# Attention scores from two float32r parts on two halves of the partitions, instead of three bfloat16 parts on all of them

## The chip, the cores and the metric

One NeuronCore of a Trainium2 chip runs the whole program. The metric is the device time of one execution in microseconds (us), the median of several runs. Where a profile is read, it is that of one execution.

The engines are named as in the profile: PE is TensorE (PEld its weight loads), DVE is VectorE, ACT is ScalarE, POOL is GpSimd, and SP issues most DMAs.

## The reference, cut to what matters

The input has 16 batches of 512 rows with 256 columns, and a context of 64 rows per batch. There are 16 heads of 16 columns. Causal self-attention and cross-attention are added, projected and put on the residual; a second part (router, 15 experts of which two are taken per row, a convolution) follows and is not touched by the change.

```python
q = _heads(x @ Wq + bq)
k = _heads(x @ Wk + bk)
att = jnp.einsum('bhqd,bhkd->bhqk', q, k) * scale
att = jnp.where(causal[None, None], att, -jnp.inf)
y = jnp.einsum('bhqk,bhkd->bhqd', jax.nn.softmax(att, axis=-1), v)
qc = _heads(x @ Wcq + bcq)
kc = _heads(cross_input @ Wck + bck)
attc = jnp.einsum('bhqd,bhkd->bhqk', qc, kc) * scale
y = y + jnp.einsum('bhqk,bhkd->bhqd', jax.nn.softmax(attc, axis=-1), vc)
```

## The kernel before, in words

**Parts and stack.** PE multiplies bfloat16 numbers here, so every query and key (q, cq, k, ck) is split into three bfloat16 parts. A score is then the sum of six products of parts, which one matmul forms: the `stack` of a head holds 6 x 16 = 96 rows of the right parts on the partitions (queries in its first 1024 columns, self and cross, keys in the next 576). `projected` (ACT, L857 and L866) takes the projections from PSUM into `q32` and rounds the high part; DVE subtracts it (`subtract_part`, L1228), ACT rounds the middle part (`middle_part`, L873), POOL subtracts again (`low_parts`, L758). SP writes the parts to `qk_scratch` in DRAM and reads them back into the stack by seven DMAs for each pair of heads.

**Maxima first.** The softmax needs each row's maximum before the exponentials. PE forms all scores once with the queries on the output partitions (`max_unit`, L1499 the causal mask as a matmul of `ident_b` with `tri`, L1502 self, L1495 cross); DVE takes the negated maxima from PSUM (L1288, `nmax`). POOL splits the maxima into three bfloat16 parts, PE turns them (L1415), DVE copies them (L1292), and SP writes them as rows 96 to 98 of the stack, against rows of ones on the key side.

**Scores second.** PE forms the scores again with the keys on the output partitions, 99 rows deep (`score_unit`, L1465); ACT takes the exponential (L929), POOL sets the masked part to zero (L746), and PE multiplies with the values: `pv_cross` (L1511) and `pv_self` (L1529). These write 64 and 32 output columns at a time, two or four side by side. Their sums are turned back by PE (L1439) and divided on DVE (L1303, L1305).

**Order.** A batch is worked on in two halves of eight heads (c = 0 and 1). Each half begins with the four projections (L1452 to L1455, which are float32r already) with six maxima units between them, and then has 24 slots, one score unit each: X (cross, two heads), A (the first key tile), B (the second and fourth) and C (the third, two heads). Beside each slot stand the maxima units of the other half and, from tables (`PREV_UNITS`, `CUR_UNITS`, `NEXT_UNITS`), the work of the batch before and of the batch after. All engines run these fixed lists in order. PE writes scores to a ring of three PSUM banks that ACT empties (`scalar_bank`) and maxima to a ring of three that DVE empties (`vector_bank`); `claim_s` and `claim_v` wait until the unit three places back is emptied.

Of the 16 batches, the first and last bodies lack the work of a batch before or after; one body of the loop takes 68 us, and the experts and the combination follow from about 1118 us on.

## Time and profile before

| what | value |
|---|---|
| median of 3 runs | 1546.53 us (1541.81 to 1547.79) |
| the profiled execution | 1541.58 us |
| its span, first to last instruction | 1539.5 us |
| PE busy | 1426.0 us, 93% of the span |
| DVE, ACT, POOL busy | 1150.7, 896.6, 901.0 us |
| mean granted TensorE clock | 0.989 |

A busy PE is counted from modelled ends of matmuls, which overlap; how long PE is taken by one matmul is better read from the distance between the starts of neighbours in the timeline. The profiled execution is 5 us below the median of the runs.

### The profile page before, as it was taken

Reading aid. Unit: us, or ns where it says so; the run is one execution under the profiler, and the core shown is the slowest. Engines: PE = TensorE matmul, PEld = TensorE weight load, DVE = VectorE, ACT = ScalarE, POOL = GpSimd, SP = SyncE. Lnnn points to the kernel's source line nnn. Section 1 sums busy time; section 2 is a strip of 40 time slices with the busy share of each in tenths; the row PEclk is TensorE's granted clock in tenths of the full one; section 3 lists DMA queues with packets and bytes.
Section 4 is the critical chain, followed back from the end, with each engine's and each line's share of the span. In section 5 each row is a group of like instructions: output and inputs, shape, how many; then the busy total and the mean of one; then the engine's idle time right before and its main releaser. Section 6 shows DMA issues by size and latency. Waiting matters only on the chain.

```text
span 1539.5 us, 36199 instructions
## 1 busy us (share of the span) xinstructions
PE 1426.0 (93%) x11288; PEld 950.0 (62%) x11288; DVE 1150.7 (75%) x3026; ACT 896.6 (58%) x1907; POOL 901.0 (59%) x1643
## 2 busy tenths in 40 slices
PE   4899999999999999999999999999979898889997
PEld 3456556656665665556655655665446787778675
DVE  6787887878788787877888787878644555665687
ACT  3466676666667666666667666666724555555211
POOL 4245566574756666475666657575654554665683
PEclk8999999999999999999999999999999999999999
DMA  6745544545464554545455464545644575444695
GB/s 175 200 131 138 150 146 135 178 131 157 136 179 136 147 174 134 165 135 157 141 162 156 123 192 125 159 137 162 194 154 149 171 223 163 146 145 150 222 334 186
DMA packets 184123, 250.01 MB, mean 162 GB/s; under 512 B 32024, under 2 KB 134560, under 8 KB 183936
## 3 DMA queue, kind: packets, MB, share of 16 engines
q1 hardware_dynamic: 149680, 185.60, 42.6%
q0 software_dynamic: 13008, 36.65, 6.7%
q10 hardware_dynamic: 21248, 25.46, 4.9%
q8 instruction: 94, 1.54, 0.4%
q14 instruction: 93, 0.76, 0.2%
HBM read 150.06 MB, written 95.97 MB: 160 GB/s over the span
## 4 chain that ended last, share of the span: by engine, by line
PE 63%; DVE 18%; ACT 11%; issue 5%; DMA 1%; POOL 1%; SPq 0%; another core or an unknown queue 0%; DVEq 0%; ACTq 0%; POOLq 0%
PE vector_bank L2025 8%; PE pv_self L1529 8%; DVE nmax L1288 8%; PE scalar_bank L1465 7%; PE vector_bank L1502 5%; PE vector_bank L1575 4%; PE vector_bank L1439 3%; PE vector_bank L1499 3%; ACT q L857 3%; PE scalar_bank L1452 2%; PE scalar_bank L1453 2%; PE scalar_bank L1455 2%; ACT parts L866 2%; PE vector_bank L2359 2%; ACT parts L873 2%
## 5 line engine op out<-in xcount | busy, mean ns | idle before, releaser
L1288 DVE TENSOR_REDUCE nmax<-vector_bank 128x1 f32<-128x384 f32 (+4 forms) x832 | 511.7, 640 | 74.2 <-PE vector_bank L1502 69.5
L929 ACT ACTIVATE pt<-scalar_bank 128x512 f32<-128x512 f32 x640 | 362.7, 605 | 175.7 <-PE scalar_bank L1465 165.9
L746 POOL TENSOR_SCALAR_AFFINE_SELECT pt<-pt 128x256 f32<-128x256 f32 (+1 forms) x640 | 222.5, 362 | 206.0 <-ACT pt L929 184.0
L1465 PE MATMUL scalar_bank<-stack 99*64 99x512 bf16 (+4 forms) x1280 | 284.4, 319 | 2.3 <-ACT pt L929 1.0
L1502 PE MATMUL vector_bank<-stack 96*128 96x128 bf16 (+3 forms) x1024 | 244.1, 301 | 0.0
L1854 POOL DMA_INDIRECT rows<-pt x143 | 138.8, 970 | 121.4 <-DVE pt L1983 69.4
L1499 PE MATMUL vector_bank<-tri,ident_b 128*128 128x128 bf16 (+2 forms) x704 | 175.5, 249 | 21.5 <-DMA stack<-qk_scratch 10.5
L1529 PE MATMUL pv_self<-pt,vst 128*32 128x512 f32 (+3 forms) x2048 | 161.0, 438 | 0.1
L705 POOL DMA_INDIRECT rows<-xn,slot x128 | 132.8, 1037 | 44.2 <-issue 26.3
L1499 PEld LDWEIGHTS vector_bank<-tri,ident_b 128*128 128x128 bf16 x704 | 66.9, 97 | 145.0 <-DVE nmax L1288 60.0
L2025 PE MATMUL vector_bank<-pt 128*128 128x128 f32 x1144 | 152.2, 277 | 2.2 <-DVE pt L1953 2.2
L758 POOL TENSOR_TENSOR parts<-q,parts 128x1600 bf16<-128x1600 f32 x30 | 96.9, 3231 | 80.8 <-ACT parts L873 80.4
L2025 PEld LDWEIGHTS vector_bank<-pt 128*128 128x128 f32 x1144 | 140.0, 193 | 2.7 <-ACT pt L1868 2.6
L1465 PEld LDWEIGHTS scalar_bank<-stack 99*128 99x128 bf16 (+1 forms) x1280 | 101.5, 100 | 63.8 <-ACT pt L929 23.5
L857 ACT ACTIVATE q<-scalar_bank,bias 128x512 f32<-128x512 f32 (+1 forms) x128 | 75.4, 589 | 85.7 <-PE scalar_bank L1455 69.9
L1502 PEld LDWEIGHTS vector_bank<-stack 96*128 96x128 bf16 x1024 | 95.8, 99 | 28.7 <-issue 0.5
L1529 PEld LDWEIGHTS pv_self<-pt,vst 128*32 128x32 f32 x2048 | 52.5, 109 | 83.8 <-issue 60.6
L1977 DVE TENSOR_TENSOR pt<-pt,vector_bank 128x128 f32<-128x128 f32 x143 | 40.5, 283 | 73.2 <-ACT pt L1875 63.1
L1228 DVE TENSOR_TENSOR q<-q,parts 128x512 f32<-128x512 f32 (+1 forms) x128 | 82.1, 649 | 14.2 <-ACT parts L866 12.2
L1452 PE MATMUL scalar_bank<-xnT,w_qk 128*128 128x512 f32 x192 | 86.5, 450 | 2.4 <-DVE xnT_low L1073 2.4
L1883 ACT ACTIVATE pt<-pt 128x256 f32<-128x256 f32 x143 | 85.9, 601 | 0.1
L929 ACT ACTIVATE ct<-scalar_bank 128x512 f32<-128x512 f32 x128 | 71.9, 590 | 22.6 <-PE scalar_bank L1465 20.5
(320 smaller groups left out, 2864.6 us busy)
## 6 DMA issues: line engine op xcount, KB each, us to landing
qk_scratch<-parts SPq DMA_DIRECT2D x31, 1200.0 KB, 4.5
stack<-qk_scratch SPq DMA_DIRECT2D x120, 192.0 KB, 2.9
pt<-rows SPq DMA_DIRECT2D x143, 132.0 KB
stack<-qk_scratch SPq DMA_DIRECT2D x248, 72.0 KB, 2.5
stack<-qk_scratch SPq DMA_DIRECT2D x124, 128.0 KB, 3.0
stack<-qk_scratch SPq DMA_DIRECT2D x240, 36.0 KB, 2.1
pt<-rows SPq DMA_DIRECT2D x8, 1024.0 KB, 8.3
stack<-rows SPq DMA_DIRECT2D x8, 1024.0 KB, 11.5
```

The lines of the kernel that those rows point to most:

```text
L705: pool.indirect_dma_start(out=rows[:, :], out_offset=bass.IndirectOffsetOnAxis(ap=slot[:, i:i + 1], axis=0), in_=src[:, i % QT, :], in_off ...
L746: pool.affine_select(out=v, in_=v, compare_op=ALU.is_ge, fill=0.0, base=0, pattern=pat, channel_multiplier=-1).then_inc(masked, 1)
L857: act.activation(q32[:, cols], bank(kind, b, ("proj", c, i))[:, 0:cols.stop - cols.start], ACT.Identity, bias=bias[:, 2 * i + c:2 * i + c ...
L929: act.activation(dst, bank(kind, b, ("st", c, k))[:, :], ACT.Exp, scale=SCALE).then_inc(scalar_drained, 1)
L1288: dve.tensor_reduce(dst, src, axis=AX, op=ALU.max, negate=True).then_inc(vector_drained, 1)
L1452: pe.matmul(ps[:, :], wq[n][:, k, c, :], xnT[:, k, :], start=(k == 0), stop=False)
L1465: return pe.matmul(out, stack[c][0:rows, head, key0:key0 + nk], stack[c][0:rows, head, q0:q0 + nq], start=True, stop=True, **kw)
L1499: pe.matmul(ps[:, 0:n * w].rearrange("p (h t) -> p h t", t=w)[:, :, qt * P:w], ident_b[:, :], tri[:, 0:n, :], start=True, stop=False, skip ...
L1502: last = pe.matmul(ps[:, i * w:(i + 1) * w], stack[c][0:STACK, h0 + i, qt * P:(qt + 1) * P], stack[c][0:STACK, h0 + i, K0:K0 + w], start=F ...
L1529: last = pe.matmul(pv_self[32 * j:32 * j + 32, kt * P:T], vst[:, c and 1 + b % 2, kt, at:at + 32], src, start=(kt == KT_ORDER[0]), stop=(k ...
L1854: pool.indirect_dma_start(out=self.rows[:, :], out_offset=bass.IndirectOffsetOnAxis(ap=self.xg[r][:, self.C:self.C + 1].bitcast(U32), axis=0),
L2025: last = pe.matmul(psGU[q][:, m * P:(m + 1) * P], self.staged[q][:, c, m, :], self.xT[q][:, c, :], start=(c == 0), stop=(c == KC - 1))
```

## The change

The queries and keys are split into two float32r parts instead of three bfloat16 ones, so a score needs three products (high x high, low x high, high x low): 3 x 16 = 48 rows, 50 with two rows of maxima. Two heads fit on the partitions now, one from partition 0 on and one from partition 64 on (`stacked`). Score units and maxima units are therefore formed in pairs, whose matmuls alternate between the two halves and write to two banks (`score_pair`, `max_pair`). A slot pair has its masks first, then the products of the maxima, then the scores, then everything else of the two slots. A cross unit of the scores now has 128 output columns, half of them zeros, and adds two heads in one bank; a cross unit of the maxima has all four query tiles of two heads. There are 28 maxima units in a half of a batch instead of 26. `subtract_part` and `middle_part` are gone from the loop, the low part is one subtraction on POOL, `q32` lies where the low part goes, the maxima have two parts, and a pair of heads is read back by four DMAs. The rows of ones and zeros are set once at the start by DVE and POOL (`stack_constants`).

```diff
-    ALLC = 3 * T + TC
-    Q0, CQ0, K0, KC0 = 0, T, 2 * T, 3 * T
-    STACK, MROWS = 6 * D, 3
+    Q0, CQ0, K0, KC0 = 0, T, 2 * T, 3 * T + TC
+    ALLC = KC0 + TC
+    ROWC = ALLC + TC
+    STACK, MROWS, HALF = 3 * D, 2, P // 2
...
-    GROUP = [("X", 0), ("X", 1), ("A", 0), ("B", 0), ("A", 1), ("B", 1), ("C", 0),
-             ("A", 2), ("B", 2), ("A", 3), ("B", 3), ("C", 2)]
+    GROUP = [("X", 0), ("X", 1), ("A", 0), ("A", 2), ("A", 1), ("A", 3), ("B", 0), ("B", 2), ("B", 1), ("B", 3),
+             ("C", 0), ("C", 2)]
...
-        for qt in range(QT):
-            n = {0: 4, 1: 2, 2: 1, 3: 1}[qt]
-            MAXU += [("self", qt, h, n) for h in range(HEAD_GROUP * g, HEAD_GROUP * (g + 1), n)]
-        MAXU += [("cross", qt, HEAD_GROUP * g, HEAD_GROUP) for qt in range(0, QT, 2)]
+        for qt, n in ((0, 2), (1, 2), (2, 1), (3, 1)):
+            MAXU += [("self", qt, HEAD_GROUP * g + 2 * a + e, n) for e in range(0, 2, n) for a in range(2)]
+        MAXU += [("cross", 0, HEAD_GROUP * g + 2 * a, 2) for a in range(2)]
...
+        units = iter(range(SM_PRE, NSM, 2))
+        for k in range(0, NST, 2):
+            if k != without:
+                u = next(units)
+                out[k] += [u, u + 1]
-    BESIDE = [spread(5), spread(6)]
+    BESIDE = [spread(0), spread(8)]
...
+        if k % 2:
+            return []
-        for table, on in ((PREV_UNITS, prev), (CUR_UNITS, cur), (NEXT_UNITS, nxt)):
-            if on and (c, k) in table:
-                out.append(table[c, k])
+        for at in ((c, k), (c, k + 1)):
+            for table, on in ((PREV_UNITS, prev), (CUR_UNITS, cur), (NEXT_UNITS, nxt)):
+                if on and at in table:
+                    out.append(table[at])
...
-    scr = nc.dram_tensor("qk_scratch", (KC, 3, P, ALLC), BF16, kind="Internal").ap()
+    scr = nc.dram_tensor("qk_scratch", (KC, 2, P, ALLC), F32, kind="Internal").ap()
...
+            wq_all, wq_low_all, wv, wv_low, xnT, xnT_low, stack_all, parts = [
+                    ("stack", [P, KC, HEAD_GROUP, ROWC]), ("parts", [P, 2, ALLC]))]
...
-        q32 = sb("q32", [P, ALLC])
-        parts = sb("parts", [P, 3, ALLC], BF16)
-        stack_all = sb("stack", [P, KC, HU, ALLC], BF16)
+        q32 = parts[:, 1, :].bitcast(F32)
...
-            return 16 * 7 * (n - pair % 2)
+            return 16 * 4 * n
+        def stacked(c, h, rows):
+            at = HALF * (h // 2 % 2)
+            return stack[c][at:at + rows, h // HEAD_GROUP * 2 + h % 2, :]
...
+        def stack_constants(eng, c, done):
+            at_once = c == 0
+            eng.memset(stack[c][:, :, ALLC:ROWC].bitcast(F32), 0.0).then_inc(done, 1)
+            for i, at in enumerate((HALF // 2, HALF + HALF // 2)):
+                rows = stack[c][at:at + HALF // 2, :, :].bitcast(F32)
+                for j, (cols, value) in enumerate(((slice(K0, K0 + T), 1.0), (slice(K0 + T, KC0), 0.0), (slice(KC0, ALLC), 1.0))):
+                    if not at_once:
+                        eng.wait_ge(done, 7 + 3 * i + j)
+                    eng.memset(rows[:, :, cols], value).then_inc(done, 1)
...
+            def query_side(c, pair):
+                rows = scr[c].rearrange("s (d h) t -> (s d) h t", h=HU)
+                at, j = HALF * (pair % 2), pair // 2 * 2
+                for to, n in ((0, 2), (2, 1)):
+                    sp.dma_start(stack[c][at + to * D:at + (to + n) * D, j:j + 2, 0:K0].bitcast(F32),
+                                 rows[0:n * D, 2 * pair:2 * pair + 2, 0:K0]).then_inc(stack_in[c][pair], 16)
...
+                for to, n in ((0, 1), (1, 2)):
+                    sp.dma_start(stack[c][at + to * D:at + (to + n) * D, j:j + 2, K0:ALLC].bitcast(F32),
+                                 rows[0:n * D, 2 * pair:2 * pair + 2, K0:ALLC]).then_inc(stack_in[c][pair], 16)
...
-            pool.memset(one_rows[1], PAIR_OF_ONES).then_inc(setup_pool, 1)
-            pool.wait_ge(setup_pool, 7)
+            stack_constants(pool, 1, setup_pool)
...
+                high, low = (mparts[g][:, :, i, :, :] for i in range(MROWS))
+                pool.tensor_copy(high, src).then_inc(msplit_step, 1)
+                pool.wait_ge(msplit_step, n)
+                pool.tensor_tensor(low, src, high.bitcast(F32), ALU.subtract).then_inc(msplit_done, 1)
...
-                pool.wait_ge(m_ready, 4 * SPLIT.upto(kind, b, c))
-                pool.tensor_tensor(parts[:, 2, :], q32[:, :], parts[:, 1, :], ALU.subtract).then_inc(split_done, 1)
+                pool.wait_ge(h_ready, 4 * SPLIT.upto(kind, b, c))
+                pool.tensor_tensor(parts[:, 1, :], q32[:, :], parts[:, 0, :].bitcast(F32), ALU.subtract).then_inc(split_done, 1)
...
                     if i == (2 if kind == "pro" else 0) and n > 1:
                         act.wait_ge(scr_written, 16 * (n - 1))
+                    act.activation(q32[:, cols], bank(kind, b, ("proj", c, i))[:, 0:cols.stop - cols.start], ACT.Identity,
+                                   bias=bias[:, 2 * i + c:2 * i + c + 1]).then_inc(scalar_drained, 1)
...
-                    if i in (1, 2):
-                        middle_part(kind, b, c, i - 1)
-            def middle_part(kind, b, c, i):
-                act.wait_ge(r_ready, 4 * SPLIT.upto(kind, b, c) - 3 + i)
-                act.activation(parts[:, 1, COLS[i]], q32[:, COLS[i]], ACT.Copy).then_inc(m_ready, 1)
...
-            dve.memset(one_rows[0], PAIR_OF_ONES).then_inc(stack_ones, 1)
+            stack_constants(dve, 0, stack_ones)
+            dve.memset(parts[:, :, K0 + T:KC0].bitcast(F32), 0.0).then_inc(stack_ones, 1)
...
-                        if nxt:
-                            subtract_part(kind, b, c, i)
-                        if kind == "pro" and i > 0:
-                            low_part(kind, b, c, i - 1)
+                        if kind == "pro":
+                            low_part(kind, b, c, i)
...
+            def score_pair(kind, b, c, k):
+                g, units = k // len(GROUP), [GROUP[(k + i) % len(GROUP)] for i in range(2)]
+                what = units[0][0]
+                banks = [claim_s(kind, b, ("st", c, k + i)) for i in range(2)]
+                def mm(out, head, key0, q0, nq, start=True, stop=True):
+                    of = stacked(c, HEAD_GROUP * g + head, rows)
+                    return pe.matmul(out, of[:, key0:key0 + P], of[:, q0:q0 + nq], start=start, stop=stop)
+                last = [None, None]
+                for step in range({"X": 2, "A": 1, "B": 2, "C": 2}[what]):
+                    for i, (_, j) in enumerate(units):
+                        ps = banks[i]
+                        if what == "X":
+                            last[i] = mm(ps[:, :], 2 * j + step, KC0 - step * TC, CQ0, T, start=(step == 0), stop=(step == 1))
+                        elif what == "A":
+                            last[i] = mm(ps[:, :], j, K0, Q0, T)
+                        elif what == "B":
+                            at, n = ((0, 3), (3, 1))[step]
+                            last[i] = mm(ps[:, at * P:(at + n) * P], j, K0 + (1 if step == 0 else 3) * P, Q0 + (T - n * P), n * P)
+                        else:
+                            last[i] = mm(ps[:, step * 2 * P:(step + 1) * 2 * P], j + step, K0 + 2 * P, Q0 + 2 * P, 2 * P)
+                for ins in last:
+                    ins.then_inc(scalar_filled, 1)
+            def mask_maxima(kind, b, c, k):
+                banks = []
+                for i in range(2):
+                    what, qt, _, n = MAXU[k + i]
+                    ps = claim_v(kind, b, ("sm", c, k + i))
+                    banks.append(ps)
+                    if what == "self":
+                        w = (qt + 1) * P
+                        pe.matmul(ps[:, 0:n * w].rearrange("p (h t) -> p h t", t=w)[:, :, qt * P:w], ident_b[:, :],
+                                  tri[:, 0:n, :], start=True, stop=False, skip_group_check=True)
+                return banks
+            def max_pair(kind, b, c, k, banks):
+                what, qt, _, n = MAXU[k]
+                last = [None, None]
+                steps = [(q, e) for q in range(QT) for e in range(n)] if what == "cross" else [(qt, e) for e in range(n)]
+                for at, (q, e) in enumerate(steps):
+                    for i in range(2):
+                        of = stacked(c, MAXU[k + i][2] + e, STACK)
+                        if what == "cross":
+                            last[i] = pe.matmul(banks[i][:, at * TC:(at + 1) * TC], of[:, CQ0 + q * P:CQ0 + (q + 1) * P], of[:, KC0:ALLC],
+                                                start=True, stop=True)
+                        else:
+                            w = (qt + 1) * P
+                            last[i] = pe.matmul(banks[i][:, e * w:(e + 1) * w], of[:, Q0 + q * P:Q0 + (q + 1) * P], of[:, K0:K0 + w],
+                                                start=False, stop=(e == n - 1), skip_group_check=True)
+                for ins in last:
+                    ins.then_inc(vector_filled, 1)
...
+            def side_by_side(kind, b, c, k):
+                maxima = [name for name in besides(kind, c, k) if name[0] == "sm"][::2]
+                scores = PARTS[kind][1]
+                if scores and k == len(GROUP):
+                    pe.wait_ge(m_in[c][1], 16 * HEAD_GROUP * (b + 1))
+                for n, (_, of, u) in enumerate(maxima):
+                    max_pair(kind, b, of, u, mask_maxima(kind, b, of, u))
+                if scores:
+                    score_pair(kind, b, c, k)
...
-                for k in range(NST):
+                for k in range(0, NST, 2):
+                    side_by_side(kind, b, c, k)
                     if cur:
-                        narrow_products(kind, b, c, k)
...
-                    beside(kind, b, c, k)
+                    for name in besides(kind, c, k):
+                        if name[0] != "sm":
+                            other_unit(kind, b, c, k, name)
...
-                            for k in (2 * i, 2 * i + 1):
-                                max_unit(kind, b, 1 - c, k)
+                            max_pair(kind, b, 1 - c, 2 * i, mask_maxima(kind, b, 1 - c, 2 * i))
```

The tables that place the other work are shifted by a few slots; what that does is shown by the order on the engines. PE, in the second half of a batch (c = 1), between the two runs of value products that are left over from the first half. Before, where L1499 are masks, L1502 and L1495 maxima, L1465 scores, L1439 turned sums and L1529 value products:

```order
L1465 MATMUL scalar_bank<-stack 128x512
L1499 MATMUL vector_bank<-tri,ident_b 128x128
L1502 MATMUL vector_bank<-stack 128x512
L1465 MATMUL scalar_bank<-stack 128x384
L1465 MATMUL scalar_bank<-stack 128x128
L1499 MATMUL vector_bank<-tri,ident_b 128x128
L1502 MATMUL vector_bank<-stack 128x512
L1465 MATMUL scalar_bank<-stack 128x256 x2
L1495 MATMUL vector_bank<-stack 128x64 x8
L1439 MATMUL vector_bank<-ident,usum 128x128 x4
L1465 MATMUL scalar_bank<-stack 128x512
L1529 MATMUL pv_self<-pt,vst 32x128 x4
```

The same place after, where L1489 are masks, L1506 and L1502 maxima, L1457 scores, L1405 turned maxima and L1533 value products:

```order
L1405 MATMUL vector_bank<-ident,mparts 64x128
L1489 MATMUL vector_bank<-tri,ident_b 128x128 x2
L1506 MATMUL vector_bank<-stack 128x512 x2
L1457 MATMUL scalar_bank<-stack 128x512 x2
L1502 MATMUL vector_bank<-stack 128x64 x16
L1457 MATMUL scalar_bank<-stack 128x384 x2
L1457 MATMUL scalar_bank<-stack 128x128 x2
L1533 MATMUL pv_self<-pt,vst 32x128 x4
L1533 MATMUL pv_self<-pt,vst 32x256 x4
L1429 MATMUL vector_bank<-ident,usum 128x128 x4
```

Maxima and scores alternate by pairs now, and each run of them stands between matmuls that use all rows (masks, L1429) or 32 columns (L1533).

PE at the end of the projections and the first slots of a second half, before:

```order
L1455 MATMUL scalar_bank<-xnT_low,w_qk 128x512 x2
L1499 MATMUL vector_bank<-tri,ident_b 128x128
L1502 MATMUL vector_bank<-stack 128x384
L1499 MATMUL vector_bank<-tri,ident_b 128x128
L1502 MATMUL vector_bank<-stack 128x384
L1446 MATMUL scalar_bank<-ctxT,w_ck 128x64
L1465 MATMUL scalar_bank<-stack 64x512 x4
L1511 MATMUL pv_cross<-ct,vcst 64x512 x2
L1499 MATMUL vector_bank<-tri,ident_b 128x128
L1502 MATMUL vector_bank<-stack 128x384
```

And after:

```order
L1445 MATMUL scalar_bank<-xnT_low,w_qk 128x512 x2
L1489 MATMUL vector_bank<-tri,ident_b 128x128 x2
L1506 MATMUL vector_bank<-stack 128x384 x2
L1436 MATMUL scalar_bank<-ctxT,w_ck 128x64
L1489 MATMUL vector_bank<-tri,ident_b 128x128 x2
L1506 MATMUL vector_bank<-stack 128x384 x2
L1457 MATMUL scalar_bank<-stack 128x512 x4
L1515 MATMUL pv_cross<-ct,vcst 64x512 x2
L1489 MATMUL vector_bank<-tri,ident_b 128x128 x2
L1506 MATMUL vector_bank<-stack 128x512 x2
```

The first cross scores follow a pair of maxima now, and the cross value products come between two kinds of matmuls that differ from them.

DVE in the projections of a second half, before:

```order
L1288 TENSOR_REDUCE nmax<-vector_bank 128x4
L1288 TENSOR_REDUCE nmax<-vector_bank 128x2
L1228 TENSOR_TENSOR q<-q,parts 128x512
L1288 TENSOR_REDUCE nmax<-vector_bank 128x2
L1288 TENSOR_REDUCE nmax<-vector_bank 128x1
L1228 TENSOR_TENSOR q<-q,parts 128x512
L1288 TENSOR_REDUCE nmax<-vector_bank 128x1 x2
L1228 TENSOR_TENSOR q<-q,parts 128x512
L1228 TENSOR_TENSOR q<-q,parts 128x64
L1045 BN_STATS stats<-xt 128x6
```

And after, where L1281 takes the maxima and L1043 belongs to the next batch:

```order
L1281 TENSOR_REDUCE nmax<-vector_bank 128x2 x4
L1281 TENSOR_REDUCE nmax<-vector_bank 128x1 x2
L1043 BN_STATS stats<-xt 128x6
L1281 TENSOR_REDUCE nmax<-vector_bank 128x1 x2
L1148 TENSOR_TENSOR place<-place,m 128x64
```

The subtractions are gone, and the first query tile takes two reductions of two heads where it took one of four.

## Rows read from the trace of the kernel before

**Rows 1.** Busy time by engine in one body of the loop (count in brackets)

```profile
295.26:363.20 67.94, 65.49 (x574) 40.74 (x578) 55.72 (x152) 45.57 (x91) 42.55 (x87) 1.00 0.52 152
```

**Rows 2.** What PE waited for in that body: total us, times, longest

```profile
PE vector_bank L1566 <- DVE nmax L1288: 0.6, 1, 0.6
...
PE vector_bank L1439 <- DVE nmax L1288: 0.2, 1, 0.2
```

**Rows 3.** Timeline of PE, slots of that body: start us, length us

```profile
297.12 0.38 PE L1502 MATMUL vector_bank<-stack 96*128 96x512 bf16 x1
297.33 0.38 PE L1465 MATMUL scalar_bank<-stack 99*128 99x384 bf16 x2
297.55 0.22 PE L1499 MATMUL vector_bank<-tri,ident_b 128*128 128x128 bf16 x1
...
297.83 0.38 PE L1465 MATMUL scalar_bank<-stack 99*128 99x256 bf16 x2
298.05 0.40 PE L1495 MATMUL vector_bank<-stack 96*128 96x64 bf16 x8
298.29 0.65 PE L1439 MATMUL vector_bank<-ident,usum 128*128 128x128 f32 x4
298.77 0.38 PE L1465 MATMUL scalar_bank<-stack 99*128 99x512 bf16 x1
299.08 0.86 PE L1529 MATMUL pv_self<-pt,vst 128*32 128x128 f32 x16
299.87 0.39 PE L1465 MATMUL scalar_bank<-stack 99*128 99x384 bf16 x2
```

**Rows 4.** Timeline of PE, cross scores and cross value products

```profile
306.64 0.62 PE L1465 MATMUL scalar_bank<-stack 99*64 99x512 bf16 x4
307.10 1.03 PE L1511 MATMUL pv_cross<-ct,vcst 128*64 128x512 f32 x4
308.06 0.23 PE L1499 MATMUL vector_bank<-tri,ident_b 128*128 128x128 bf16 x1
```

**Rows 5.** Timeline of PE, the projections, whose numbers are float32r

```profile
325.04 0.39 PE L1453 MATMUL scalar_bank<-xnT,w_qk_low 128*128 128x512 f32 x1
325.27 0.40 PE L1452 MATMUL scalar_bank<-xnT,w_qk 128*128 128x512 f32 x1
```

**Rows 6.** Timeline of PE, values of the next batch, float32r too

```profile
300.33 0.48 PE L1403 MATMUL vector_bank<-w_v,xnT 128*128 128x256 f32 x2
300.65 0.40 PE L1403 MATMUL vector_bank<-w_v_low,xnT 128*128 128x256 f32 x2
300.89 0.40 PE L1403 MATMUL vector_bank<-w_v,xnT_low 128*128 128x256 f32 x2
```

**Rows 7.** Timeline of PE in the experts, float32 with 128 columns

```profile
1262.12 0.39 PE L2025 MATMUL vector_bank<-pt 128*128 128x128 f32 x2
1262.35 0.60 PE L2033 MATMUL pv_cross<-stack,pt 128*128 x2
```

**Rows 8.** Weight loads in that body: busy us, mean ns

```profile
L1502 PEld LDWEIGHTS vector_bank<-stack 96*128 96x128 bf16 x64 | 5.9, 98 | 1.8
L1453 PEld LDWEIGHTS scalar_bank<-xnT,w_qk_low 128*128 128x128 f32 x12 | 2.3, 190 | 0.3
```

**Rows 9.** Timeline of PE at the start

```profile
11.34 0.42 PE L1432 MATMUL scalar_bank<-ident,ctile 128*128 128x128 f32 x1
11.69 0.27 PE L1369 MATMUL vector_bank<-ident,pt 8*128 8x8 f32 x1
```

**Rows 10.** DVE's groups by line in that body: busy us, mean ns

```profile
L1288 DVE TENSOR_REDUCE nmax<-vector_bank 128x1 f32<-128x512 f32 x17 | 11.5, 684 | 3.8 <-PE vector_bank L1502 3.8
L1288 DVE TENSOR_REDUCE nmax<-vector_bank 128x1 f32<-128x384 f32 x16 | 8.5, 549 | 0.2
L1228 DVE TENSOR_TENSOR q<-q,parts 128x512 f32<-128x512 f32 x6 | 4.9, 809 | 0.1
```

**Rows 11.** Timeline of DVE at the start

```profile
1.34 1.98 DVE L999 MEMSET stack<- 32x2304 int32 x1 [1.34 <-PEq L2429]
```

281 lines of the change are left out of this document (98 added, 183 removed).

## The prediction

> **What bounds the kernel now.** I read the busy time of the stages first, then one body of the attention loop: what PE waited for in it, and PE's timeline. One body, which is one batch, takes 67.94 us, and PE is busy in 65.49 of them, DVE in 55.72, ACT in 45.57, POOL in 42.55 [rows 1]. PE's waits that the profile names are five and make 2.2 us, nearly all for a maximum on DVE [rows 2]. So 16 batches are bound by the list of instructions on PE, with DVE close behind, and I price the change there. The stage of the experts behind is not touched. Since the lengths in the timeline overlap, a price is the distance from one start to the next.
>
> **What goes from PE.** With bfloat16, a score or maximum of 512 columns takes 0.21 to 0.22 us (297.12 to 297.33), 384 and 128 columns together 0.22 (297.33 to 297.55), two of 256 0.22, eight of 64 0.24 [rows 3], and a cross score unit pair, whose 64-column halves run side by side, 0.46 [rows 4]. Per batch that is 16 A, 16 B and 8 C units at 0.22 (8.8 us), four X pairs (1.84), 16 maxima of 512 (3.52), 16 of 384 at three quarters of 0.22 (2.64), eight of two 256 and four of four 128 (2.64), and eight cross maxima (1.92): 21.4 us. The masks stay in sum.
>
> **What comes.** A step is now a pair of float32r matmuls, one on each half of the rows. If the two run side by side as the cross scores and cross value products do by columns [rows 4], a step costs what one float32r matmul costs: 0.23 us at 512 columns [rows 5], 0.12 at 256 (two in 0.24) [rows 6], about 0.175 between them at 384. For 128 and 64 columns the loop shows no float32r. The nearest row is float32 with 128 columns and a weight load for each matmul, 0.115 each [rows 7]. A float32 load is slow here: its record is 190 ns where bfloat16's is 98 [rows 8], and where it cannot hide behind a long matmul it shows: the first pair of the value matmuls takes 0.32 instead of 0.24, 0.08 more [rows 6]. Another 0.03 of it lie behind the small matmul in front, one of eight in 0.24 [rows 3], so a load is about 0.11. I take 0.115 for both narrow forms. The lower bound is 0.06 and 0.03, as with bfloat16; the upper one 0.23, two loads in turn. The steps of a batch are 24 of 512 columns (5.52), 16 of 384 (2.8), 16 of 256 (1.92), 16 of 128 (1.84) and 32 of 64 (3.68): 15.8 us. PE gains 5.6 us per batch. The cross maxima alone lose 1.8 of it: 32 steps at 0.115 for what took 1.92.
>
> **What the alternation costs.** When the matmuls change their form, PE stops: the score at 298.77 has 512 columns and takes 0.22, yet the 32-column value products behind it start 0.31 later [rows 3], 0.09 for the change. The trace of before has no matmul pair on row halves, so whether a change between all rows and half the rows stops PE is the unknown. The one hint is at the start: a small transposition on eight rows begins 0.35 us after one on all rows [rows 9], where four transpositions take 0.48 [rows 3], 0.12 each, and at most twice that at half the clock; 0.11 is left over, though it may also wait for DVE there. I take 0.09 for every change. Counted over the lists of one batch, PE changes its form 25 times now and 73 times after: the masks, transpositions and float32r projections use all rows, the scores and maxima half of them, the value products 32 or 64 columns. 48 more changes at 0.09 are 4.3 us. Behind a stop the first load cannot hide either: 29 entries into the row halves at 0.11 are 3.2 us. Together 7.5 us, more than the 5.6 gained: 1.9 us more per batch, 30 us in 16. The bounds of this term are 0 and 7.5; I stay at the upper end because the change by columns is measured and the hint by rows agrees.
>
> This is the Trainium skill's rule that speaks against the change: TensorEngine Tiling, Key Properties, says that changing the tiling mode, unlike changing the tile, drains TensorE. The trace agrees for columns, 0.09 us; by the rule the sum is the one above, without it PE would be 4 us per batch ahead.
>
> **The other engines.** DVE loses six wide subtractions at 0.81 [rows 10] and two narrow ones, about 5.3 us; it gains four reductions, since the first query tile takes two of 256 columns instead of one of 512. From 684 ns at 512 and 549 at 384 [rows 10] one of 256 is about 414 ns, so 0.14 more each, 0.6 in all. ACT loses the middle parts and POOL half of the splitting of maxima. None of this is on PE's list: it comes in only by PE's waits. If DVE is never late, 2.2 us per batch go [rows 2]. On the other side units are claimed in pairs from a ring of three banks, so the second of a pair waits for the one emptied two places back. A pair of 512-column maxima takes DVE 1.37 us, PE's slot with masks, two stops, a load and two steps about 0.9; DVE was as far behind before (a little over 1 us for two slots of PE). I allow up to 1 us more per batch for eight such pairs, and take zero between. On SP a pair of heads is read by four DMAs instead of seven, and the first pair of a half can be read only after slot 10 instead of 6; the second was at slot 11 already and its use is half a batch later, so the read stays hidden behind some 15 us of slots. Cover gone, it would be SP's four issues on the path. The write of the parts grows by a third and was under the same cover.
>
> **Start.** DVE sets 2304 columns in 1.98 us before it can take the first statistics [rows 11]; after, about 5500, some 2.7 us more, and POOL as many ahead of the first root. The split of the first projections loses two steps on the other hand. I take 1 us, bounds 0 and 3.
>
> **The sum.** 1541.6 us of the profiled execution, plus 30, plus 1, is 1573. The runs' median is 5 us above the profiled one, so 1578, 2.0% slower. Its own range by the waits and the start is 1540 to 1600.
>
> **Rivals.**
> *Row halves change freely* (faster). If PE doesn't stop between all rows and row halves, the 4.3 us go, and about half of the exposed loads, 1.6, as they hide behind masks. The batch is then 4.0 us shorter, 64 in all: 1483. For it: a form on 99 rows follows one on 128 without any stop [rows 3]; against it: the columns and the start. It decides from 0.05 us per change down: 48 x 0.05 + 3.2 is the gain.
> *The halves take turns* (much slower). If the two loads queue, every step takes at least 0.23: 0.055 more in 16 steps, 0.11 in 16, 0.115 in 48, 8.2 us a batch and 130 in all, 1708; with the second load of each entry 1760. If the loads overlap but the matmuls don't, the wide steps double, 10.2 us a batch, 1742. For it: no row shows two matmuls of different rows. Against it: column forms start side by side, float32 too [rows 4].
> The skill's page TensorE: Matmul & The Clock Gate, Part 3, says that a weight load overlaps running matmuls when its row group differs, and that matmuls on different row groups start about 4 ns apart. No run here shows that yet; it speaks for the sum and against the turns.
> *DVE's relief pays* (no change). If the waits for DVE vanish, 2.2 us a batch or 35 us come back: 1543.
>
> **Chances.** The forecast 0.53, no change by DVE's relief 0.14, free row halves 0.13, turns 0.20. A measurement of this kernel can tell about 0.5% from no change, 8 us. Faster: the free halves, half of the relief case and a small tail, 0.22; the same: the other half of it and the forecast's lower edge, 0.12; slower 0.66. The range for 8 in 10 reaches from 1485, at the free halves, to 1700, just under the turns; it leaves out half of the first and nearly all of the second.
>
> **What would show it.** After, in one batch: the two matmuls of a pair start within some 10 ns of each other and the next pair 0.23 us later at 512 columns; 16 cross maxima take 0.9 us; a mask is followed by its maxima 0.2 us after its end rather than at once; PE's waits for DVE are no longer than 2.2 us; a batch takes 69 to 71 us. The forecast is wrong if masks and maxima follow without a stop, if pairs start 0.2 us apart, or if the wait for DVE changes by more than 2 us a batch.

## The result, and the profile after

The changed kernel takes 1778.72 us (median of 9 runs, 1772.85 to 1782.99) against 1544.02 (10 runs): a ratio of 1.1523, 95% interval 1.1494 to 1.1552. That is 235 us or 15% slower, where 2% and at most 1700 us were forecast. The profiled execution has a span of 1784.2 us. Of the 245 us between the two profiled executions 230 lie in the attention loop, 12 in the start and 3 in the stage of the experts. Of the runs below, three of the four of e1 (with the profiled one) and the profiled one of e2 are more than 1.5% above the fastest of their kernel and count as slow, so what is read from these two profiles is approximate.

The windows view gives the same eleven bodies of the loop, the second to the twelfth, first of before, then of after (us; busy time by engine; granted clock, the first of the last three numbers):

```profile
215.18:964.08 748.90, 722.30 (x6270) 449.27 (x6271) 612.90 (x1662) 501.35 (x991) 468.51 (x957) 1.00 0.52 151
```

```profile
257.17:1171.00 913.83, 839.90 (x6315) 513.16 (x6314) 611.56 (x1618) 468.22 (x903) 451.45 (x870) 0.91 0.59 138
```

A body takes 83.08 us instead of 68.08, 15.0 more. DVE, ACT and POOL do no more than before. Two things differ: PE is idle for 6.7 us of a body instead of 2.4, and the granted clock is 0.91 instead of 1.00. The waits of PE in one body (total us, times, longest), where [rows 2] had 2.2 us in all:

```profile
PE vector_bank L1489 <- DVE nmax L1281: 3.4, 10, 0.7
PE vector_bank L1405 <- DVE xnT_low L1071: 0.7, 1, 0.7
PE vector_bank L1429 <- DVE nmax L1281: 0.7, 2, 0.5
PE vector_bank L1502 <- DVE nmax L1281: 0.6, 1, 0.6
```

With five smaller ones they make 6.6. They stand mostly at the masks (L1489), whose bank DVE has not emptied, with the slot pair's scores behind them. PE's timeline in that body, to be read against [rows 3]:

```profile
353.66 0.28 PE L1489 MATMUL vector_bank<-tri,ident_b 128*128 128x128 bf16 x2
353.88 0.50 PE L1506 MATMUL vector_bank<-stack 48*128 48x512 f32 x2
354.22 0.40 PE L1457 MATMUL scalar_bank<-stack 50*128 50x512 f32 x2
354.55 1.71 PE L1533 MATMUL pv_self<-pt,vst 128*32 128x512 f32 x16
356.19 0.30 PE L1405 MATMUL vector_bank<-ident,mparts 128*64 128x128 f32 x1
357.21 0.23 PE L1489 MATMUL vector_bank<-tri,ident_b 128*128 128x128 bf16 x1 [0.72 <-DVE nmax L1281]
357.81 0.23 PE L1489 MATMUL vector_bank<-tri,ident_b 128*128 128x128 bf16 x1 [0.37 <-DVE nmax L1281]
...
359.34 1.08 PE L1502 MATMUL vector_bank<-stack 48*128 48x64 f32 x16 [0.63 <-DVE nmax L1281]
360.23 0.51 PE L1457 MATMUL scalar_bank<-stack 50*128 50x384 f32 x4
360.67 1.34 PE L1533 MATMUL pv_self<-pt,vst 128*32 128x128 f32 x16
```

Two masks take 0.22 where two in a row need 0.11: the change of form behind them is 0.1. The maxima take 0.34, 0.23 and a load of 0.11. The scores behind them hide their load: 0.23 and the next change. The two matmuls of a pair start 3 ns apart in the trace. The sixteen cross maxima take 0.89. So the steps and stops shown here behave as forecast, and the form changes 73 times a body in the trace, as counted. No wait of PE in the loop names a DMA: the reads of the stack stay hidden, as forecast. At 357 us it is not the list that counts: PE waits 1.1 us for a bank, and the scores wait with it.

DVE just before that, and POOL beside it:

```profile
352.77 0.55 DVE L1281 TENSOR_REDUCE nmax<-vector_bank 128x1 f32<-128x384 f32 x1
353.24 3.05 DVE L1148 TENSOR_TENSOR place<-place,m 128x64 f32<-128x64 f32 x1
356.21 0.36 DVE L1055 BATCH_NORM_AGGREGATE mv<-stats 128x2 f32<-128x6 f32 x4
356.50 0.65 DVE L1281 TENSOR_REDUCE nmax<-vector_bank 128x1 f32<-128x512 f32 x1
```

```profile
352.47 3.74 POOL L771 TENSOR_TENSOR parts<-parts 128x1664 fp32r<-128x1664 f32 x1 [2.26 <-ACT parts L874]
```

An addition of 64 columns takes 3.05 us and ends within 0.1 us of POOL's subtraction, near 356.2; it does so in 14 of the 16 batches. Before, the same addition took 0.21: POOL's subtraction, which then waited for the middle parts too, began 0.5 us after it had ended. That the one stands behind the other is tested below (e1). Last, the granted clock (the number before the last two) through parts of that body:

```profile
353.66:356.19 2.53, 2.53 (x24) 0.83 (x23) 2.53 (x1) 0.24 (x1) 2.53 (x1) 1.00 0.76 229
356.19:360.20 4.01, 2.29 (x27) 1.49 (x24) 3.61 (x15) 2.80 (x6) 2.36 (x7) 1.00 0.34 136
360.97:364.30 3.33, 3.33 (x25) 1.97 (x15) 1.85 (x12) 1.35 (x3) 0.81 (x2) 0.50 0.85 338
364.30:372.00 7.70, 7.11 (x53) 4.86 (x52) 6.30 (x26) 2.84 (x7) 2.79 (x7) 1.00 0.59 147
...
378.30:381.36 3.06, 1.66 (x11) 1.01 (x13) 2.15 (x5) 2.25 (x5) 0.82 (x2) 1.00 0.00 0
381.40:391.60 10.20, 10.20 (x66) 4.87 (x66) 3.26 (x6) 3.26 (x6) 3.57 (x10) 0.50 0.50 90
391.60:402.00 10.40, 10.05 (x74) 6.73 (x66) 5.02 (x12) 4.86 (x9) 7.16 (x9) 1.00 0.61 137
```

The clock is halved, from 2.4 to 1.2 GHz, behind the two stretches with the long waits, 356 to 360 and 378 to 381. The second time it stays so for 10 us, although PE no longer waits: nearly all of its work there is on 48 and 50 rows or on 32 and 64 columns.

Two groups that answer to [rows 8] and [rows 10], the weight loads of the maxima in the whole run and the new reductions of two heads in that body (busy us, mean ns):

```profile
L1506 PEld LDWEIGHTS vector_bank<-stack 48*128 48x128 f32 x1024 | 88.8, 190 | 45.6 <-issue 18.9
```

```profile
L1281 DVE TENSOR_REDUCE nmax<-vector_bank 128x2 f32<-128x256 f32 x8 | 3.0, 413 | 0.1
```

And DVE at the start, to [rows 11]:

```profile
0.93 0.27 DVE L385 MEMSET stack<- 128x256 f32 x1 [0.93 <-PEq L2436]
1.68 2.31 DVE L391 MEMSET stack<- 32x2048 f32 x3 [0.48 <-issue]
4.47 2.31 DVE L391 MEMSET stack<- 32x2048 f32 x3 [0.48 <-issue]
```

Loads and reductions have the price that was forecast (0.19 and 0.41); the settings end at 6.8 us instead of 3.3.

### The profile page after: what moved, and what is told of

Same layout as the page of the kernel before. It is cut to its first block, busy times and chain, and to the rows that moved or that the text cites. A ratio compares the mean times of both kernels' runs of the same rounds, so it can differ in the third digit from the quotient of the medians.

```text
span 1784.2 us, 36018 instructions
## 1 busy us (share of the span) xinstructions
PE 1601.0 (90%) x11352; PEld 1046.9 (59%) x11352; DVE 1145.5 (64%) x2969; ACT 849.4 (48%) x1779; POOL 880.2 (49%) x1521
## 4 chain that ended last, share of the span: by engine, by line
PE 70%; DVE 19%; ACT 5%; issue 4%; SPq 1%; DMA 1%; POOL 1%; another core or an unknown queue 0%; DVEq 0%; ACTq 0%; POOLq 0%
DVE nmax L1281 9%; PE pv_self L1533 9%; PE vector_bank L2032 7%; PE vector_bank L1506 7%; PE vector_bank L1502 5%; PE scalar_bank L1457 4%; PE vector_bank L1489 4%; PE vector_bank L1429 4%; PE vector_bank L1393 4%; PE vector_bank L1579 3%; PE scalar_bank L1442 3%; PE scalar_bank L1443 2%; PE scalar_bank L1445 2%; PE pv_cross L1515 2%; DVE place L1148 2%
## 5 line engine op out<-in xcount | busy, mean ns | idle before, releaser
L1281 DVE TENSOR_REDUCE nmax<-vector_bank 128x1 f32<-128x384 f32 (+4 forms) x896 | 506.8, 607 | 228.1 <-PE vector_bank L1506 169.5
L1489 PE MATMUL vector_bank<-tri,ident_b 128*128 128x128 bf16 (+1 forms) x768 | 157.9, 248 | 73.7 <-DVE nmax L1281 54.8
L1457 PE MATMUL scalar_bank<-stack 50*128 50x512 f32 (+3 forms) x1280 | 197.3, 370 | 8.4 <-ACT ct L930 4.7
L1506 PE MATMUL vector_bank<-stack 48*128 48x128 f32 (+3 forms) x1024 | 188.5, 406 | 0.0
L1533 PE MATMUL pv_self<-pt,vst 128*32 128x512 f32 (+3 forms) x2048 | 185.1, 492 | 0.3
L1489 PEld LDWEIGHTS vector_bank<-tri,ident_b 128*128 128x128 bf16 x768 | 65.1, 99 | 186.5 <-DVE nmax L1281 117.3
L1457 PEld LDWEIGHTS scalar_bank<-stack 50*128 50x128 f32 x1280 | 122.9, 207 | 26.5 <-ACT ct L930 8.9
L771 POOL TENSOR_TENSOR parts<-parts 128x1664 fp32r<-128x1664 f32 x30 | 111.8, 3726 | 50.5 <-ACT parts L874 50.2
L870 ACT ACTIVATE parts<-scalar_bank,bias 128x512 f32<-128x512 f32 (+1 forms) x128 | 75.5, 590 | 115.8 <-PE scalar_bank L1445 89.3
L1506 PEld LDWEIGHTS vector_bank<-stack 48*128 48x128 f32 x1024 | 88.8, 190 | 45.6 <-issue 18.9
L1533 PEld LDWEIGHTS pv_self<-pt,vst 128*32 128x32 f32 x2048 | 57.8, 120 | 98.1 <-issue 88.3
L1429 PE MATMUL vector_bank<-ident,usum 128*128 128x128 f32 x512 | 90.1, 310 | 11.2 <-DVE nmax L1281 10.0
L1502 PEld LDWEIGHTS vector_bank<-stack 48*128 48x128 f32 x1024 | 76.9, 225 | 37.1 <-DVE nmax L1281 29.2
L1502 PE MATMUL vector_bank<-stack 48*128 48x64 f32 x1024 | 84.0, 310 | 12.1 <-DVE nmax L1281 12.1
L1429 PEld LDWEIGHTS vector_bank<-ident,usum 128*128 128x128 f32 x512 | 63.6, 156 | 46.3 <-DVE nmax L1281 30.5
```

Source lines behind the costliest of these rows:

```text
L1281: dve.tensor_reduce(dst, src, axis=AX, op=ALU.max, negate=True).then_inc(vector_drained, 1)
L1429: last = pe.transpose(ps[:, t * P:(t + 1) * P], usum[w, g][:, t * P:(t + 1) * P], ident[:, :])
L1457: return pe.matmul(out, of[:, key0:key0 + P], of[:, q0:q0 + nq], start=start, stop=stop)
L1489: pe.matmul(ps[:, 0:n * w].rearrange("p (h t) -> p h t", t=w)[:, :, qt * P:w], ident_b[:, :], tri[:, 0:n, :], start=True, stop=False, skip ...
L1502: last[i] = pe.matmul(banks[i][:, at * TC:(at + 1) * TC], of[:, CQ0 + q * P:CQ0 + (q + 1) * P], of[:, KC0:ALLC], start=True, stop=True)
L1506: last[i] = pe.matmul(banks[i][:, e * w:(e + 1) * w], of[:, Q0 + q * P:Q0 + (q + 1) * P], of[:, K0:K0 + w], start=False, stop=(e == n - 1) ...
```

## The experiments

The theory after this reading (A): PE stands at masks that claim a bank too early, DVE is late because POOL blocks it and because units come in pairs, and the clock falls behind the waits. Rival B: the changes of form are the larger loss. Rival C: matmuls on half the rows lower the clock by themselves. (A change of form is one between all rows, half of them, and 32 or 64 columns, as in the prediction; "waits" are those of PE.) Bodies below are means of the same eleven; each kernel has four runs, and the median of before is that of the same chip (1542 to 1547 us).

**POOL's subtraction in pieces** (e1):

```diff
-                pool.tensor_tensor(parts[:, 1, :], q32[:, :], parts[:, 0, :].bitcast(F32), ALU.subtract).then_inc(split_done, 1)
+                for i in range(4):
+                    at = slice(i * ALLC // 4, (i + 1) * ALLC // 4)
+                    last = pool.tensor_tensor(parts[:, 1, at], q32[:, at], parts[:, 0, at].bitcast(F32), ALU.subtract)
+                last.then_inc(split_done, 1)
```

> The changed kernel, with POOL's subtraction of the low part in four instructions of a quarter of the columns each instead of one of 3.74 us. Theory A (a DVE addition of 64 columns takes 3.05 us instead of 0.21 because it stands until POOL's one long subtraction ends; DVE is late for the maxima behind it, PE waits and loses its clock): the DVE instruction falls to about 1 us or less, the batch loses 2 to 4 of its 83 us, total 1720 to 1750 us. Rival (that instruction is slow for another reason, or PE's waits have another source): it stays at 3.05 us, or falls without any effect, total 1770 to 1785 us.

Measured: 1736.88 us; three runs lie at 1736 to 1743, the profiled one among them, and one at 1709, at a mean clock of 0.96 instead of 0.94. The addition on DVE falls to 0.37, and the pieces of POOL together take 4.15, from 347.40 on:

```profile
348.17 0.37 DVE L1151 TENSOR_TENSOR place<-place,m 128x64 f32<-128x64 f32 x1
```

```profile
256.11:1136.94 880.83, 817.76 (x6315) 497.33 (x6314) 582.52 (x1618) 468.27 (x903) 458.54 (x936) 0.94 0.61 143
```

A body is 80.08 in this profile, 3.0 shorter, and the clock 0.94. The block on DVE is real. It costs about 42 us by three of the runs and up to 69 by the fourth, clock included. The Trainium skill, SBUF — State Buffer, section on the two separate sides, says that a port pair shared by DVE and GpSimd is locked for a whole instruction, against a DVE operation with two SBUF inputs. The traces of the changed kernel and of e1 agree: the addition ends within 0.1 us of the POOL instruction in front of it, one of 3.74 us or one of 1.06. In e10 below the addition starts at 323.81, 0.04 ahead of POOL's 3.77 us, and takes 0.21: what counts is which of the two starts first.

**Scores first** (e2), with one more pair of changes around each pair of units:

```diff
-                for n, (_, of, u) in enumerate(maxima):
-                    max_pair(kind, b, of, u, mask_maxima(kind, b, of, u))
                 if scores:
                     score_pair(kind, b, c, k)
+                for n, (_, of, u) in enumerate(maxima):
+                    max_pair(kind, b, of, u, mask_maxima(kind, b, of, u))
```

> The changed kernel, with a slot pair's scores ahead of its masks and maxima. PE's changes of form rise from 73 to 98 per batch. Theory A (PE stands at the masks, which claim a bank that DVE has not emptied, and after such waits its clock is halved): waits fall by up to 4.6 us per batch and the half clock costs 5.2 us less, against 25 more changes at 0.095 us (2.4 us) and some 20 more loads that show at 0.11 us (2.2 us): 5 us less per batch, total about 1695 us, mean granted clock 0.97 or more. Rival B (the changes of form are the main loss): slower than the changed kernel, 1820 to 1860 us. Rival C (matmuls on half the rows lose the clock by themselves, whatever PE waits for): the clock stays at 0.92, total 1760 to 1790 us.

Measured: 1845.36 us, ratio 1.1891 (1.1826 to 1.1957); the profiled run is at 1865 us, the other three at 1830 to 1849. **Masks last** (e3) has the scores first too, then the maxima, and adds the masks to them:

```diff
-                    max_pair(kind, b, of, u, mask_maxima(kind, b, of, u))
+                    banks = mask_maxima(kind, b, of, u, masks=False)
+                    max_pair(kind, b, of, u, banks, last_mask=True)
...
+                        last[i] = pe.matmul(banks[i][:, 0:n * w].rearrange("p (h t) -> p h t", t=w)[:, :, qt * P:w], ident_b[:, :],
+                                            tri[:, 0:n, :], start=False, stop=True, skip_group_check=True)
```

> The changed kernel, with the scores of a slot pair first, then the products of its maxima, and the masks last, added to them. The changes of form are 78 per batch instead of 73, so the order is nearly alone what differs. Theory A (waits at the masks, and the half clock that follows them): 4.6 us of waits and 5.2 us of half clock go, 0.5 us of changes come, about 9 us less per batch, total about 1630 us, clock 0.97 or more. Rival B (changes of form are the main loss): 1770 to 1795 us. Rival C (row halves lose the clock by themselves): the waits go but the clock stays near 0.92, about 1710 us.

Measured: 1804.06 us, ratio 1.1649 (1.1598 to 1.1699). The bodies of e2, then of e3, and two of e3's waits in two bodies:

```profile
262.53:1231.08 968.55, 916.71 (x6315) 544.59 (x6314) 609.00 (x1618) 463.69 (x902) 455.14 (x870) 0.86 0.55 130
```

```profile
268.09:1188.25 920.16, 840.89 (x6315) 518.22 (x6314) 610.42 (x1618) 463.46 (x903) 454.90 (x870) 0.91 0.59 137
```

```profile
PE scalar_bank L1457 <- ACT pt L930: 3.7, 8, 0.9
PE vector_bank L1506 <- DVE nmax L1281: 3.1, 9, 0.6
```

In this form theory A fell. In e2 the waits do shrink, from 6.6 to 4.7 us a body, but the clock sinks to 0.86 with 98 changes (over the whole run 0.89 in the profiled execution and 0.90 to 0.91 in the others, against 0.92 to 0.93): waits alone don't explain it. The total of e2 lies in B's range. That of e3 lies in no range; B's, up to 1795 us, is the nearest, with five changes more. In e3 the waits don't shrink (6.9): the scores now come sooner and wait for the banks that ACT empties, and the maxima come behind them. So moving the masks does not mend the change.

**The order without the parts** (b1): the kernel before, with its slots taken in pairs, masks and maxima of both in front, and the tables of the change:

```diff
-            out += [("sm", 1 - c, u) for u in BESIDE[c][k]]
+            out += [("sm", 1 - c, u) for u in BESIDE[c][k] + BESIDE[c][k + 1]]
...
-                for k in range(NST):
-                    if cur:
-                        narrow_products(kind, b, c, k)
+                for k in range(0, NST, 2):
+                    beside(kind, b, c, k, True)
+                    if cur:
+                        narrow_products(kind, b, c, k)
```

> The kernel before, with its three bfloat16 parts on all rows, in the order of the change: slots in pairs, masks and maxima of a pair in front of its scores, the other work moved by the same few slots. It has 25 changes of form per batch, as before. Theory A (order and waits are the larger part): PE's waits for DVE rise from 2.1 to 4 to 7 us per batch and the clock falls, total 1600 to 1690 us. Rival B (the parts on row halves, with their changes of form, are the larger part): within 10 us of before, 1535 to 1555 us, clock 0.98 to 0.99.

Measured: 1598.68 us, ratio 1.0335 (1.0292 to 1.0379).

```profile
221.79:1003.77 781.98, 735.38 (x6228) 441.15 (x6271) 614.88 (x1661) 496.99 (x991) 471.08 (x957) 1.00 0.49 145
```

```profile
PE vector_bank L1504 <- DVE nmax L1293: 2.9, 10, 0.4
PE vector_bank L1444 <- DVE nmax L1293: 1.5, 2, 0.8
```

These are the first of its waits in two bodies, 7.0 us in all, 3.5 a body. The order alone costs 52 us, 3.0 a body, of which 1.8 are idle time of PE (4.2 instead of 2.4). The total is just under A's range, and neither A's 4 us of waits nor its loss of clock came; B's 1555 is far below. The clock stays at 1.00: with all rows at work 3.5 us of waits don't halve it. No kernel here has 6.6 us of them in its loop with all rows at work. The larger part of the loss comes with the parts, or with parts and order together.

**More and fewer rows** (e6, e7). Rows that are zero on the queries' side, between the parts and the maxima, bring the matmuls from 48 and 50 rows to 62 and 64; the other kernel takes the maxima from 34 rows.

```diff
-    STACK, MROWS, HALF = 3 * D, 2, P // 2
+    STACK, MROWS, HALF = P // 2 - 2, 2, P // 2
```

```diff
-                        of = stacked(c, MAXU[k + i][2] + e, STACK)
+                        of = stacked(c, MAXU[k + i][2] + e, 2 * D + 2)
```

> The changed kernel, with rows of zeros put between a head's 48 rows of parts and its two rows of maxima: its maxima units work on 62 rows instead of 48, its score units on 64 instead of 50. Number, columns and order of all matmuls in the loop are the same; the start sets 2 x 4096 columns more. Theory C (the clock follows how much of the array works, so that matmuls on part of the rows lower it): granted clock from 0.92 to 0.96 or more, a batch from 83 us to 78 to 80, total 1700 to 1750 us. Rival A (only PE's waits for DVE lower the clock): clock 0.92, batch 83 us, total 1775 to 1795 us.

> The changed kernel, with the maxima formed from 34 of the 48 rows, which leaves out most of the third product of parts in the maxima (they only scale the exponentials, so they need not be exact). Nothing else changes. Theory C: more stretches at half clock, granted clock 0.90 or less, batch 85 us or more, total 1795 to 1840 us. Rival A: as the changed kernel, clock 0.92, 1770 to 1788 us.

Measured: 1760.24 us, ratio 1.1415 (1.1378 to 1.1451), and 1824.69 us, ratio 1.1831 (1.1779 to 1.1884). Bodies of e6, then of e7:

```profile
263.32:1146.80 883.48, 808.51 (x6315) 492.61 (x6314) 610.59 (x1618) 468.27 (x903) 450.73 (x870) 0.95 0.61 143
```

```profile
258.71:1201.07 942.36, 869.28 (x6315) 537.58 (x6315) 612.59 (x1618) 468.53 (x903) 453.31 (x870) 0.88 0.57 134
```

With 34, 48 and 62 rows in the maxima the clock is 0.88, 0.91 and 0.95, and a body 85.67, 83.08 and 80.32, by the same list of instructions and with PE idle for 6.6, 6.7 and 6.8 us. So the rows bear on the clock, as C says, though e6 gained less than its range; whether they do so without waits, e10 tells. A hundredth of clock is 5.35 / 7 = 0.76 us a body, so the missing nine hundredths cost an estimated 6 to 7 of the 15 us, if the same price holds up to 1.00. **Both remedies together** (e8):

> More rows and POOL's subtraction in four pieces together. Theory C with the DVE instruction that stood behind POOL: both savings, batch 76 to 77.5 us at full clock, clock 0.97 or more, total 1660 to 1700 us. Rival A: what the pieces alone gave, 1725 to 1745 us.

Measured: 1726.98 us, ratio 1.1179 (1.1146 to 1.1213), 78.59 a body at a clock of 0.96. The clock is nearly what theory C said, the time is in the rival's range. Against three of e1's runs the rows gain 10 us here, where alone they gained 18; against its fourth, at 1709, they gain nothing. How the two remedies add up stays open.

**The price of a change of form** (b3), in the kernel before:

```diff
-                    pe.matmul(ps[:, 0:n * w].rearrange("p (h t) -> p h t", t=w)[:, :, qt * P:w], ident_b[:, :],
-                              tri[:, 0:n, :], start=True, stop=False, skip_group_check=True)
+                    pe.matmul(ps[:, 0:n * w].rearrange("p (h t) -> p h t", t=w)[:, :, qt * P:w], ident_b[0:P // 2, :],
+                              tri[0:P // 2, 0:n, :], start=True, stop=False, skip_group_check=True)
```

> The kernel before, with its masks multiplied from rows 0 to 63 alone (the mask of queries 64 to 127 of a tile is left out of the maxima, which only makes some maxima larger than needed). Columns, order and number of matmuls are as before; PE's changes of form rise from 25 to 105 per batch, since every run of masks is now on half the rows between matmuls on all of them. Theory (a change between all rows and half of them stops PE as a change of columns does): 80 changes at 0.095 us and some 44 loads that show at up to 0.05 us, 7.6 to 9.8 us more per batch, batch 74 to 78 us, total 1650 to 1700 us. Rival (row halves change freely): 1535 to 1555 us.

Measured: 1626.28 us, ratio 1.0551 (1.0511 to 1.0592).

```profile
322.06 0.39 PE L1465 MATMUL scalar_bank<-stack 99*128 99x512 bf16 x1
322.38 0.23 PE L1499 MATMUL vector_bank<-tri,ident_b 64*128 64x128 bf16 x1
322.54 0.39 PE L1502 MATMUL vector_bank<-stack 96*128 96x512 bf16 x1
```

The score takes 0.32 instead of 0.22 and the mask 0.16 instead of 0.06 [rows 3]: 0.10 for each change between all rows and half of them. The batch, though, is 73.05, only 5.0 longer instead of 7.6 to 9.8. PE is busy for 6.5 us more and idle for 0.9 instead of 2.4: part of the stops went where PE had waited anyway. The mechanism is as expected, the total below its range.

**No masks in the maxima** (e9 on e8, b2 on before). A maximum over more keys serves the softmax as well. In b2 (e9 does the same in pairs):

```diff
-                    pe.matmul(ps[:, 0:n * w].rearrange("p (h t) -> p h t", t=w)[:, :, qt * P:w], ident_b[:, :],
-                              tri[:, 0:n, :], start=True, stop=False, skip_group_check=True)
...
-                                         stack[c][0:STACK, h0 + i, K0:K0 + w], start=False, stop=(i == n - 1),
-                                         skip_group_check=True)
+                                         stack[c][0:STACK, h0 + i, K0:K0 + w], start=True, stop=True)
```

> The changed kernel with more rows, POOL's pieces, and no masks in the maxima (the maxima are then over all keys of the tile, which the softmax allows; the scores are masked as before). Per batch 48 masks (16 of 256 columns at 0.11, 32 of 128 at 0.056: 3.5 us) and 11 of 73 changes of form (1.0 us) go. Theory D (PE's own list sets the time where it doesn't wait for DVE): 3 to 4.5 us less per batch, total 1655 to 1680 us. Rival (PE only waits longer for the maxima on DVE, or loses more clock without the masks' full rows): less than 1.5 us per batch, total 1705 to 1735 us.

> The kernel before without the masks in its maxima (as above). Per batch 3.75 us of PE's list go, changes of form stay 25. Theory D: 3 to 3.7 us less per batch, total 1485 to 1497 us, faster than both kernels. Rival (waits for DVE take it back): 1515 to 1545 us.

Measured: 1710.7 us for e9, ratio 1.1084 (1.1035 to 1.1134), and 1530.37 us for b2, ratio 0.9897 (0.9858 to 0.9936). They gained 16 and 14 us where at least 47 were expected. In one body of e9 PE now waits at the maxima, where masks had filled the time:

```profile
PE vector_bank L1506 <- DVE nmax L1285: 4.3, 8, 1.0
```

Much of what goes from PE's list comes back as waits, mostly for DVE: in e9 PE is busy for 4.1 us a body less than in e8 and idle for 3.3 more, and the clock is 0.93 instead of 0.96; in b2 it is busy for 2.8 less and idle for 1.4 more. The rivals hold. Still, b2 is 1.0% faster than before and the fastest kernel here that leaves nothing needed out.

**Short maxima on DVE** (e10, and b4 on before), to take DVE's lateness away:

```diff
-                        src = ps[:, 0:n * w].rearrange("p (h t) -> p h t", t=w)
+                        src = ps[:, 0:n * w].rearrange("p (h t) -> p h t", t=w)[:, :, qt * P:w]
```

> The changed kernel, in which DVE takes each maximum over the last 128 keys of a unit alone (and over 16 of 64 context rows), so its reductions of 512 columns fall from 0.68 to about 0.28 us; most columns are left out of the maxima, while PE, ACT and the softmax do what they did. DVE then does about 16 us less per batch. Theory C (waits for DVE cost 4.6 us per batch; the clock is mostly lowered by the row halves themselves): the waits go and half of the clock's loss stays, batch 76 to 79 us, clock 0.92 to 0.96, total 1670 to 1715 us. Rival A (the waits are what halves the clock): batch 72 to 73.5 us, clock 0.97 or more, total 1600 to 1630 us. Rival B (PE's own list is the loss, the waits only fill it): less than 1 us per batch, total 1762 to 1780 us.

> The kernel before with the same short reductions on DVE. It shows what PE's list costs without DVE: PE's named waits of 2.2 us per batch go, batch 65.5 to 66.5 us, total 1507 to 1525 us. If the waits were wrongly put down to DVE: 1540 to 1550 us.

Measured: 1638.02 us, ratio 1.0632 (1.058 to 1.0683), and 1511.52 us, ratio 0.9803 (0.9765 to 0.984). Bodies of e10, then of b4:

```profile
240.43:1043.42 802.99, 764.02 (x6315) 474.51 (x6314) 408.83 (x1617) 466.27 (x903) 449.48 (x869) 0.99 0.66 157
```

```profile
208.90:939.40 730.50, 711.88 (x6270) 452.62 (x6271) 474.26 (x1662) 500.51 (x991) 475.44 (x957) 1.00 0.53 155
```

This splits the loss. Without DVE's lateness a body is 73.00 after and 66.41 before: 6.6 us belong to PE's list and what is left of its waits. DVE's lateness costs 83.08 - 73.00 = 10.1 after, 68.08 - 66.41 = 1.7 before: 8.4 more. Of the 10.1 only 3.2 are idle time of PE (3.5 instead of 6.7); most of the rest goes with the loss of clock, which is nearly gone at 48 rows. The block behind POOL is gone here too, so e10 does not tell it from the other lateness. Of the expectations A came nearest, whose total was 8 us too low.

With what e6 and e7 showed, both waits and rows bear on the clock. At 48 rows it is 0.99 with 3.3 us of waits and 0.91 with 6.6, so half the rows don't lower it by themselves; at 6.6 to 6.8 us of idle time 34, 48 and 62 rows give 0.88, 0.91 and 0.95. Whether all rows would hold it at 1.00 through 6.6 us of waits was not run. Waits and rows are not all of it, since e2, with 4.7 us of waits and 98 changes, fell to 0.86; whether its further stops did that was not tried apart.

## Why the prediction was wrong

**Right: the steps, the price of a change, the start of DVE.** The two matmuls of a pair run side by side, 0.23 apart at 512 columns, and the cross maxima take 0.89 against 0.92. A change between all rows and half of them is 0.10 (0.09 forecast), a load that shows 0.11. On the stop the traces, with 0.10 us, agree with the Trainium skill, TensorEngine Tiling, Key Properties. On the pairs, whose starts are 3 ns apart, they agree with the Trainium skill, TensorE: Matmul & The Clock Gate, Part 3. "Row halves change freely" is refuted by b3. "The halves take turns" is refuted by starts 3 ns apart, although its 1708 to 1760 us lie closest to the result: a near number with a wrong mechanism. "DVE's relief pays" is refuted by the waits, which grew.

**Wrong: "take zero between" for DVE.** This is the step that failed. The prediction weighed relief of 2.2 us against at most 1 us of lateness from pairs. Measured, PE's named waits rose from 2.2 to 6.6 us a body, more than the 2 us that the prediction itself named as a sign of being wrong, and DVE's lateness costs 8.4 us a body more than before (b4, e10). Three things are in it, which overlap. Pairs with masks in front, and the other work moved with them: 3.0 a body in b1. POOL's subtraction, which the prediction counted only as relief: it starts earlier against DVE's list and blocks an addition for 2.8 us, about 3.0 a body in e1's profile with the clock that follows. And the clock, for which the sum had no term at all: an estimated 6 to 7, which by e6 and e7 hangs on the rows as well. The prediction compared busy times of DVE, 55.7 and about 51; after, DVE is as busy as before, 2.8 us of it in the blocked addition, and late, as what counts is when it is free within one slot pair.

**Mis-sized: PE's list.** Forecast +1.9 us a body, measured +6.6 without DVE's lateness. Of these, 1.7 are waits that stay (3.3 named in a body of e10, 1.6 in b4). The other 4.9 stand against 1.9. The distances between starts in the two traces, without PE's idle time, tell where they lie (4.7 us by this count). Scores and maxima go from 22.9 us a body in b4 to 22.3 in e10. The masks, which "stay in sum", go from 3.8 to 7.5: 24 stops behind them at 0.095 are 2.3 of that, and the other 1.5 may be waits too short to show as idle time, which no run tells. All the rest grows by 1.6, some 0.4 of it in the turned maxima (L1405), which are float32 now. Within the scores the narrow steps were priced too low: 384 and 128 columns take 0.44 with a change, so 0.35 instead of 0.29 (360.23 to 360.67 above).

**Mis-sized: the start.** The term was 1 us, with bounds of 0 and 3. DVE's settings delay the first transposition of the start by 2.4 us, near the 2.7 forecast for them. But the first router products of the loop come 26.8 us later, of which a body's 15 is the first batch; the other 12 belong to the start, whose clock is 0.76 over its first 91 us where it was 0.91 over 79. How much of the 12 the clock makes was not tried.

The range ended at 1700 because its upper end was that of a list on PE; no case had a late engine and a lower clock at once. Summed up, 8.4 and 6.6 make the 15.0 us a body, which over the batches (the last ones have less work) are the 230 us of the loop.

## What to carry to other kernels

Count an order change in the slot where two engines meet, not by busy time: claims that come in pairs from a ring of three make a partner late that is busy for two thirds of the time, and much of what is taken from one list may come back as a wait (b2, e9). When an engine's instruction starts earlier, look at what it may block at that moment, and cut a long instruction in pieces if a short one stands behind it. If matmuls use fewer rows and waits remain between them, give the clock a term of its own.

## What the runs showed of the hardware

- The granted clock went with the rows of the matmuls, 0.88, 0.91 and 0.95 with 34, 48 and 62 in the maxima, though PE issued the same list with the same columns and was idle for about as long; rows of zeros raised it. With 48 rows and half the waits it was 0.99 (e10).
- A change between all 128 rows and 64 stops PE for 0.10 us, for bfloat16 too (b3).
- A DVE addition of 64 columns, both inputs in SBUF, stood 2.8 us behind one POOL subtraction; where it started 0.04 us ahead of it (e10) it took 0.21. The reductions that read PSUM, as at 352.77 to 353.3, kept 0.55 beside it.
- The same list loses its clock for a different time in each body: full bodies of the changed kernel take 81.5 to 86.1 us.
